# The last quarter of an MLP weight is split at the fifth MLP step instead of the eighth

**Trace summary.** One profiled execution on the slowest core, in us unless ns is written; L12 is line 12 of the kernel. 1 busy time (PEld: TensorE's weight loads), 2 busy tenths in 40 slices (PEclk: granted clock), 3 DMA queues, 4 the chain that ended last, 5 costly groups with the idle time before them and its releaser, 6 DMA issues.

```text
span 317.8 us, 3948 instructions; the slowest of 8 cores (314.9 to 317.8 us)
## 1 busy us (share of the span) xinstructions
PE 302.4 (95%) x1484; PEld 200.3 (63%) x1484; DVE 228.2 (72%) x301; ACT 172.5 (54%) x251; POOL 160.0 (50%) x97
## 2 busy tenths in 40 slices
PE   5998999999999999999999999999995999999992
PEld 5764454555546885455555446888784788888871
DVE  0399897898489997796668748995797499432235
ACT  1379766337677603255644565716795966444430
POOL 1015849887992004465577450567356917991000
PEclk9799999999999999999999999999998799999998
DMA  6999700000040317400000003700000000043006
GB/s 130 301 322 330 250 0 3 0 2 0 2 132 0 132 27 241 132 1 2 0 2 0 2 1 122 268 8 0 0 0 0 3 0 0 2 148 117 0 2 264
DMA packets 10259, 23.41 MB, mean 74 GB/s; under 512 B 1024, under 2 KB 3200, under 8 KB 9856
## 3 DMA queue, kind: packets, MB, share of 16 engines
q1 hardware_dynamic: 10240, 23.15, 22.7%
HBM read 18.96 MB, written 4.19 MB: 73 GB/s over the span
## 4 chain that ended last, share of the span: by engine, by line
PE 81%; DVE 7%; ACT 5%; DMA 2%; POOL 2%; issue 1%; DVEq 1%; ACTq 0%
PE ring L98 22%; PE ring L99 22%; PE ring L100 22%; PE qv_bank L100 2%; PE qv_bank L99 2%; PE qv_bank L98 2%; DMA tokens<-in_x 2%; PE ring L1437 2%; PE norm_bank L1354 2%; DVE centred L917 1%; DVE wq_lo L912 1%; POOL total L572 1%; PE norm_bank L98 1%; ACT ring L740 1%; PE norm_bank L99 1%
## 5 line engine op out<-in xcount | busy, mean ns | idle before, releaser
L98 PE MATMUL ring<-wq_hi,xn_hi 128*128 128x512 f16 x120 | 45.6, 380 | 0.8 <-DVE wq_lo L912 0.5
L100 PE MATMUL ring<-wq_hi,xn_lo 128*128 128x512 f16 x120 | 45.5, 379 | 0.0
L99 PE MATMUL ring<-wq_lo,xn_hi 128*128 128x512 f16 x120 | 45.5, 379 | 0.0
L1084 DVE TENSOR_TENSOR h_lo<-ring,h_hi 128x512 fp32r<-128x512 f32 x32 | 22.0, 688 | 32.3 <-PE qv_bank L100 20.3
L740 ACT ACTIVATE ring<-ring,fc1b 128x512 f32<-128x512 f32 x32 | 21.1, 658 | 32.9 <-PE ring L100 32.9
L460 POOL TENSOR_TENSOR vn_lo<-vn,vn_hi 128x512 f16<-128x512 f32 x16 | 19.4, 1211 | 25.4 <-ACT vn_hi L591 25.4
L1007 DVE SCALAR_TENSOR_TENSOR w<-fc_staged,interp_taps,w 128x512 f32<-128x512 f32 x24 | 25.3, 1053 | 0.5
L98 PE MATMUL ring<-ek_hi,mt 128*128 128x512 f32 x64 | 25.3, 395 | 0.0
L98 PE MATMUL ring<-ll_hi,w_hi 128*128 128x512 f32 x64 | 25.1, 393 | 0.0
L99 PE MATMUL ring<-ll_lo,w_hi 128*128 128x512 f32 x64 | 25.1, 392 | 0.0
L100 PE MATMUL ring<-ll_hi,w_lo 128*128 128x512 f32 x64 | 24.9, 389 | 0.0
(11 more groups left out here) (212 smaller groups left out, 793.3 us busy)
## 6 DMA issues: line engine op xcount, KB each, us to landing
fc_staged<-in_fc_rows SPq DMA_DIRECT2D x8, 1024.0 KB, 6.1
out_dram<-tokens SPq DMA_DIRECT2D x8, 512.0 KB, 3.1
tokens<-in_x SPq DMA_DIRECT2D x4, 512.0 KB, 13.0
tokens<-in_x SPq DMA_DIRECT2D x1, 2048.0 KB, 18.8
w<-in_fc_t SPq DMA_DIRECT2D x1, 2048.0 KB, 8.7
staged<-in_wqkv_t SPq DMA_DIRECT2D x2, 512.0 KB, 8.9
staged_v<-in_wqkv_t SPq DMA_DIRECT2D x1, 1024.0 KB, 11.7
staged<-in_wqkv_t SPq DMA_DIRECT2D x1, 1024.0 KB, 15.4
```

Of the source, the lines that this page charges most:

```text
L98: nc.tensor.matmul(out, a_hi, b_hi, start=start, stop=False, skip_group_check=skip)
L99: nc.tensor.matmul(out, a_hi, b_lo, start=False, stop=False, skip_group_check=skip)
L100: return nc.tensor.matmul(out, a_lo, b_hi, start=False, stop=stop, skip_group_check=skip)
L1084: tt(h_lo[:, i % RING, :], hbank[i % RING], h_hi[:, i % RING, :].bitcast(F32), ALU.subtract).then_inc(h_lo_r.sem, 1)
```

**Starting point.**

- time, median of 3 runs: 320.14 us (319.94 to 320.42)
- the profiled execution's own time: 319.58 us
- its span, slowest core (core 0): 317.8 us
- spans of the eight cores: 314.9 to 317.8 us
- mean granted TensorE clock, by core: 0.980 to 0.991
- PE busy: 302.4 us, 95% of the span
- DVE, ACT, POOL busy: 228.2, 172.5, 160.0 us

**Task.**

```python
x = x + _L0_conv_ref(_ln_c(x), w_qkv, w_proj, b_proj)
t = _to_tokens(x)                                   # (16, 1024, 512)
t = t + _L0_ffn_ref(_ln_t(t), fc1_w, fc1_b, fc2_w, fc2_b)
# _L0_ffn_ref
ll, lh, hl, hh = _haar_dwt2(x)
ll_up = _interp_linear_last(ll, c)                  # 256 -> 512
h = gelu(einsum('bfc,hc->bfh', ll_up, fc1_w) + fc1_b)   # 2048 hidden, exact gelu
ll_new = einsum('bfh,oh->bfo', h, fc2_w) + fc2_b
return _haar_idwt2(ll_new, lh, hl, hh)
```

**Patch.** ScalarE rounds quarter 3 of `w1` at step 5 instead of step 8. GpSimd makes its low part right behind that of quarter 2, ahead of the two sums over the first half of the squares, instead of behind them. Nothing else differs.

```diff
-MLP_W1_HIGH, MLP_W2_HIGH, MLP_W2_LOW = (3, 8), 1, 7
+MLP_W1_HIGH, MLP_W2_HIGH, MLP_W2_LOW = (3, 5), 1, 7
...
-            w1_low(2)
+            for q in (2, 3):
+                w1_low(q)
             pool.wait_ge(t1.squared, 2)
             pool.wait_ge(t1.summed, 1)
             pair_rows(sq_t1[0], t1.sq_added)
             pool.wait_ge(t1.sq_added, 1)
             add(total[:, :], pair_sum[:, 0, :], pair_sum[:, 1, :], ALU.add).then_inc(t1.sq_added, 1)
-            w1_low(3)
             for h in range(2):
                 channel_pairs(1, h)
```

**Estimate beforehand.** The prediction took TensorE to bound the MLP stage, with a 3.76 us wait before the eleventh step's variance sum. 320.1 - 2.0 (chain) - 1.8 (clock) = 316.3 us, 8 times in 10 within 314.7 to 318.3 us.

**Effect.** The edit saved 1.1% of the run time.

| | before | after |
|---|---|---|
| time, median (range; 4 runs each) | 320.25 us (319.94 to 320.42) | 316.64 us (316.41 to 317.10) |
| ratio, 95% interval | | 0.989 (0.9877 to 0.9903) |
| the profiled execution's own time | 319.58 us | 317.10 us |
| its span, slowest core | 317.8 us (core 0) | 315.3 us (core 5) |
| DVE, ACT, POOL busy | 228.2, 172.5, 160.0 us | 226.1, 173.1, 159.9 us |

The kernel is 3.6 us faster, 1.1%, by the medians. The two profiled executions differ by 2.5 us only; the one after is the slowest of its four. The last row of the table leaves out the loading and the storing, which differ from core to core and from run to run. Cores 5 and 7 are the two of 91.7 us, and the two whose clock fell. Executions in which the cores of one die ran longer at a clearly lower clock are left out of every median and ratio here.

A forecast was written before the change was run, and what follows sets the result against it.

The forecast's parts named there:

- The hold of 2.0 us on VectorE's add: Before step eleven's variance sum: without the GpSimd subtraction, L1213 takes 0.7 us, not 2.72; chain and wait lose 2.0 us.
- No hold at the new place: The moved subtraction ends near 233.2, ahead of the pair sum at 234.10; VectorE's work there reads PSUM, so no hold.
- The forecast way to a slower kernel: Moved subtraction and VectorE's centring hold one another, squares' pair sum starts 2.5 us later, time 320.8 us; slower given 0.04.
- The clock, taken at 1.8 us: Behind TensorE's wait before the variance sum: a wait half as long leaves the clock up or lowers it more briefly, gaining 1.8 us.
- The sum, 320.1 - 2.0 - 1.8: Whole kernel: 320.1 us less 2.0 for the shorter chain and 1.8 for the clock gives 316.3 us.
- about 315: Whole kernel's time in us if TensorE's clock never falls behind the shortened wait; 318.1 if it falls as before.

The follow-up runs named there:

- two of the four experiments: Kernel before with the last quarter's subtraction moved later: ratio 0.9899; changed kernel with VectorE's low part of the second MLP weight moved to step 9: 0.9864.

**Why the prediction was right.**

The predicted time was 316.3 us and the measured one is 316.64. The mechanism held; that the two numbers are only 0.3 us apart is in part luck, as the clock and the sum below show. The main cause of the 3.6 us: a 2.4 us GpSimd subtraction of the last weight quarter stood where it held back a VectorE add in the chain that TensorE's variance sum waits for. It cost 2.0 us of TensorE's wait (3.76 us before, 1.73 after, on every core). Behind the longer wait TensorE's lower clock cost a further 1.0 to 1.9 us by core; with the change six cores lost nothing to it and two still lost 1.25 us.

- **The hold of 2.0 us on VectorE's add.** Right, to the size. The add with both inputs in SBUF (128x512) took 2.72 us before and 0.69 after. With only ScalarE's rounding moved to step 5, the subtraction started just ahead of the add before it, that add took 3.32 us instead of 1.23, and the time stayed the same (ratio 1.0004, 0.9986 to 1.0021). With the subtraction moved behind the sums instead of ahead of them, the time fell as with the change (0.9899, 0.9871 to 0.9928). So it is the overlap that counted, not the step of the rounding and not how early the weight is ready. The Trainium skill (SBUF — State Buffer, Who interferes with whom) says that a VectorE instruction with two SBUF inputs contends with a GpSimd instruction that reads SBUF, and that "Issue order, not op shape, decides who blocks". The traces agree: GpSimd started first and VectorE's adds took 2.0 and 2.1 us longer; VectorE's 128x2048 low part ran first and GpSimd's 128x512 sum took 3.22 us, against 1.29 us with that low part moved away.
- **No hold at the new place.** Right. ScalarE's rounding ended 0.18 us before its next input came, the moved subtraction took 2.42 us and ended 0.95 us before the pair sum could start, and VectorE's centring beside it, with one input in PSUM, stayed at 2.33 us. The forecast way to a slower kernel, in which these two hold one another and the squares' sum comes 2.5 us later, did not come about.
- **The clock, taken at 1.8 us.** Right in kind; the size was a choice between nothing and the 2.6 us of work that the slow stretch cost core 0, and the traces show less. Behind the 3.76 us wait the granted clock fell on all 8 cores; behind 1.73 us on 2 of 8. With 15 matmuls put into the long wait of the kernel before, and its end not moved, the clock stayed at 1.00 on all cores and the time fell by a ratio of 0.9939 (0.992 to 0.9957), some 1.9 us. That isolates the term: 1.93 us on the slowest core, from the first Gelu to the last matmul, and 1.2 us by the median of the cores. Core 0's 2.6 us of work shrank to 1.93 us of time in part because a core at full clock runs into one more wait of 0.3 us for a hidden row. A core that lost clock after the change still lost 1.25 us (91.65 against 90.40 us).
- **The sum, 320.1 - 2.0 - 1.8.** From the first Gelu to the last matmul the kernel before took 93.68 us by the median of the cores and 94.40 on the slowest. The filled wait gives 92.47 without clock loss, and the kernel after 90.40 on six cores and 91.68 on the slowest. So the chain gave 2.07 us, as forecast. The clock gave 1.2 us by the median of the cores and, in the profiled executions, 0.7 us between the slowest core before and the slowest after: 2.7 us in all there, and not 3.8. The medians of the times fell by 3.6 us; the remaining 0.9 us lie in the loading and the storing or in the spread between executions (0.5 us before, 0.7 after), and the runs do not tell which. The forecast of "about 315" if the clock never falls was too low by its own terms, 320.1 - 2.0 - 2.6 being 315.5, and by the traces, where the slowest core could gain 4.0 us at most.
- **What stays open.** In the profiled executions the stretch from the last matmul's start to the end of the span was 6.2 to 7.1 us before and 6.5 to 8.6 us after. The longest were on cores 4 and 5, the two that set the span after. Whether the stores of the cores collide more when the MLPs end closer together was not tried.

**What to carry to other kernels.**

Look in the timeline for an instruction that takes two or three times as long as its equals of the same shape, and for what runs on GpSimd or VectorE beside it: on the chain, such a hold is paid in full, and work that nobody waits for can be moved into a stretch where the other engine reads PSUM. Count the clock with a wait of TensorE: behind the 3.76 us wait here it cost a further 1.0 to 1.9 us. When moving work, check the new place for a hold and for its next reader; two of the four experiments ran into one.

**What the runs showed of the hardware that was not expected.**

- Behind a wait of 1.73 us TensorE's clock fell on some cores and not on others: on 2 of 8 in the kernel after, and on 1 of 8 with the subtraction moved later. Behind waits of about 0.32 and 1.35 us it fell on none, behind 3.76 and 3.82 us on all. The fall can come after the wait: on core 5 TensorE had been busy for 1.5 us again when its matmuls went from a step of 0.23 us to 0.43.
- A lower clock can cost nothing. With the subtraction moved later, the core whose clock fell took 91.65 us and one whose clock stayed up 91.60: the second waited for a late hidden row, the first came to it later and did not.
- A held VectorE instruction starts in the trace at once and is only longer (3.32 us for 1.23), so the hold shows as busy time: VectorE's busy time fell from 228.2 to 226.1 us with the same instructions in it.
